# Masked cross attention: the row maxima move from two double banks to a ring of three single banks

## What was changed

In the masked layer the maxima take three banks of 500 elements in place of two of 2 x 500, and the scores four banks in place of three; the sum of banks stays eight. Each of the old double jobs becomes two fills of one bank, with one reduction over 500 elements each. Two fills follow the scores of every step but the last: wide ones ("pair") at even steps, narrow ones ("quad", "mid") at odd steps, where the weighted sums follow at once. The 64-row blocks are made as two matmuls of 32 rows. The transposes have a fill of their own ("none") at step 3; they shared the bank of a job at step 4. Layer 0 keeps its jobs, banks and order. The core of the diff:

```diff
-        PR, SR, MR = 12, 3, 2
+        PR, SR, MR = (12, 4, 3) if masked else (12, 3, 2)
...
-        mps = [a.ps(f"mps{n}", (128, 1024)) for n in range(MR)]
+        mps = [a.ps(f"mps{n}", (128, 512 if masked else 1024)) for n in range(MR)]
...
+        if masked:
+            fills = [("pair", 0, 0, 0), ("pair", 0, 0, 1), ("quad", 0, 0, 0), ("quad", 0, 1, 0),
+                     ("pair", 0, 1, 0), ("pair", 0, 1, 1), ("none", 0, 0, 0), ("quad", 0, 2, 0),
+                     ("pair", 0, 2, 0), ("pair", 0, 2, 1), ("mid", 0, 0, 0), ("mid", 0, 0, 1),
+                     ("pair", 1, 0, 0), ("pair", 1, 0, 1), ("mid", 0, 1, 0), ("mid", 0, 1, 1),
+                     ("pair", 1, 1, 0), ("pair", 1, 1, 1), ("mid", 0, 2, 0), ("mid", 0, 2, 1),
+                     ("pair", 1, 2, 0), ("pair", 1, 2, 1)]
+            special, offset = 6, 0
+            STEPS = [range(2 * k, 2 * k + 2) for k in range(11)] + [()]
...
+                    for s in ((s0,) if kind == "pair" else (0, 1)):
+                        first, row, n = (0, 0, 128) if kind == "pair" else (128, 64 * s, 64)
+                        step = 32 if masked and kind == "mid" else n
+                        for r in (0, 1) if side is None else (side,):
+                            b, a0, bank0 = base_of(r), stack_of(h, s, r), 512 * r if side is None else 0
+                            for c in range(0, n, step):
+                                mm = pe.matmul(mps[bank][row + c:row + c + step, bank0:bank0 + NP],
+                                               qst[ut][b:b + CR, a0, first + c:first + c + step],
+                                               kst[ut][b:b + CR, a0, keys(part)], start=True, stop=True)
...
-                        elif masked:
-                            jobs = range(k, min(k + 2, NJ)) if k % 2 == 0 else ()
...
+                        for f in ((special,) if k == 4 else ()) if last else STEPS[k]:
+                            n = ALL + h if last else fill_number(2 * w + 2 + h, f)
                             pe.wait_ge(m_red, n - MR + 1)
-                            mm = None if last else maximum_job(j, bank, it, ut, h, 2 * w + 2 + h)
-                            if j == JS:
-                                other = transposes(bank, 1 - h, None if last and h == 1 else o + 1,
+                            mm = None if last else maximum_fill(f, n % MR, it, ut, h, 2 * w + 2 + h)
+                            if f == special:
+                                other = transposes(n % MR, 1 - h, None if last and h == 1 else o + 1,
...
+                if masked:
+                    col = 2 * side + s if kind == "pair" else 4 + side if kind == "mid" else 6
+                    dst, src = mxp[h][:, col, part:part + 1], mps[bank][:, 0:NP]
```

More of the change, by code:

```diff
@@ L1347, in cross_attention @@
     MT = 4 * QG // 128
-    NJ, JS = 11, 4
+    JS = 4
     KD = 3 * HD
@@ L1397, in base_of, with fill_number @@
             return 0 if masked else 64 * r
-        def job(j):
-            if j < JS:
-                return ("pair", j // PT, j % PT)
-            if j == JS:
[L1406 to L1411, removed]
+        if masked:
[7 more added lines that the diff above has]
+            STEPS = [range(2 * k, 2 * k + 2) for k in range(11)] + [()]
+        else:
+            fills = [("pair", 0, 0, None), ("pair", 0, 1, None), ("pair", 0, 2, None), ("pair", 1, 0, None), ("quad", 0, 2, 1),
+                     ("quad", 0, 0, 2), ("pair", 1, 1, None), ("pair", 1, 2, None), ("mid", 0, 0, None), ("mid", 0, 1, None),
+                     ("mid", 0, 2, None)]
+            special, offset = JS, 512
+            STEPS = [(k,) for k in range(11)] + [()]
+        NF = len(fills)
+        def fill_number(t, f):
+            return NF * t + f - (1 if masked and (t > 0 or f > special) else 0)
+        ALL = fill_number(2 * B, 0)
         def load_kq(sp, n, u, h):
@@ L1455, in window @@
                 more = w < B - U
-                j0 = 2 * NJ * (w + 1)
-                sp.wait_ge(m_red, j0 + (0 if last else JS) + 1)
+                sp.wait_ge(m_red, ALL + 1 if last else fill_number(2 * w + 2, special) + 1)
                 maximum_out(u, 1)
@@ L1465, in window @@
                 if last:
-                    sp.wait_ge(m_red, j0 + 2)
+                    sp.wait_ge(m_red, ALL + 2)
                 else:
-                    sp.wait_ge(m_red, j0 + NJ + JS + 1)
+                    sp.wait_ge(m_red, fill_number(2 * w + 3, special) + 1)
                     maximum_out(1 - u, 0)
@@ L1475, in window @@
                     sp.dma_start(v[u][:, :], scr["v"][layer, w + 2]).then_inc(v_in[u], 16)
-            sp.wait_ge(m_red, NJ + JS + 1)
+            sp.wait_ge(m_red, fill_number(1, special) + 1)
             maximum_out(0, 0)
             windows(window)
-            sp.wait_ge(m_red, 2 * NJ * B + 3)
+            sp.wait_ge(m_red, ALL + 3)
             attention_out(B - 1, 1)
@@ L1489, in _, with maximum_fill @@
                 pe.wait_ge(mask_rows[0], 32)
-            def maximum_job(j, bank, it, ut, h, th):
-                kind, s0, part = job(j)
-                if j == 0:
+            def maximum_fill(f, bank, it, ut, h, th):
+                kind, s0, part, side = fills[f]
+                if f == 0:
                     pe.wait_ge(k_in[ut][h], KQ_IN * (it + 1))
-                if j == JS and not masked:
+                if kind == "quad" and not masked:
                     pe.wait_ge(qx_sb, th + 1)
@@ L1501, in keys @@
                     return slice(n * NP, (n + 1) * NP)
+                mm = None
                 if kind == "pair" or kind == "mid":
                     for s in ((s0,) if kind == "pair" else (0, 1)):
-                        cols, row, n = (slice(0, 128), 0, 128) if kind == "pair" else (slice(128, 192), 64 * s, 64)
-                        for r in range(2):
-                            b, a0 = base_of(r), stack_of(h, s, r)
-                            mm = pe.matmul(mps[bank][row:row + n, 512 * r:512 * r + NP], qst[ut][b:b + CR, a0, cols],
-                                           kst[ut][b:b + CR, a0, keys(part)], start=True, stop=True)
@@ new lines, in maximum_fill @@
+                if kind == "quad":
+                    for place, n in enumerate((part,) if masked else range(part, part + side)):
+                        for r in range(2):
+                            for s in range(2):
+                                row, a0 = 64 * r + 32 * s, stack_of(h, s, r)
+                                left = qst[ut][0:CR, a0, 192:224] if masked else qx[ut][:, h, s, 32 * r:32 * r + 32]
+                                mm = pe.matmul(mps[bank][row:row + 32, 512 * place:512 * place + NP], left,
+                                               kst[ut][0:CR if masked else 128, a0, keys(n)], start=True, stop=True)
@@ L1525, in transposes @@
                     pe.wait_ge(mneg_sb, t + 1)
-                    mm = pe.transpose(mps[bank][0:MT, 512:640], mneg[mneg_half][:, :], ident[:, :])
+                    mm = pe.transpose(mps[bank][0:MT, offset:offset + 128], mneg[mneg_half][:, :], ident[:, :])
                 if o is not None:
@@ L1529, in transposes @@
                     for jh in range(2):
-                        mm = pe.transpose(mps[bank][0:112, 640 + jh * 128:640 + (jh + 1) * 128],
+                        at = offset + 128 + jh * 128
+                        mm = pe.transpose(mps[bank][0:112, at:at + 128],
                                           osb[out_half][:, jh * 112:(jh + 1) * 112], ident[:, :])
@@ L1571, in window @@
                         scores(w, i, u, h, k)
-                        if last:
-                            jobs = (JS,) if k == JS else ()
-                        elif masked:
-                            jobs = range(k, min(k + 2, NJ)) if k % 2 == 0 else ()
[L1578 to L1582, removed]
+                        for f in ((special,) if k == 4 else ()) if last else STEPS[k]:
+                            n = ALL + h if last else fill_number(2 * w + 2 + h, f)
                             pe.wait_ge(m_red, n - MR + 1)
-                            mm = None if last else maximum_job(j, bank, it, ut, h, 2 * w + 2 + h)
-                            if j == JS:
-                                other = transposes(bank, 1 - h, None if last and h == 1 else o + 1,
+                            mm = None if last else maximum_fill(f, n % MR, it, ut, h, 2 * w + 2 + h)
+                            if f == special:
+                                other = transposes(n % MR, 1 - h, None if last and h == 1 else o + 1,
                                                    1 - h, None if first and h == 0 else o - 1)
@@ L1598, in _ @@
             for h in range(2):
[L1599 to L1603, removed]
+                for f in range(NF):
+                    if masked and h == 0 and f == special:
+                        continue
+                    n = fill_number(h, f)
+                    ge(pe, m_red, n - MR + 1)
```

(66 more changed lines are left out.)

## The computation

```python
query = (q @ w_q.T).reshape(b, n, 32, 16).transpose(0, 2, 1, 3).reshape(b, 8, 4, n, 16)
key = (k @ w_k.T).reshape(b, s, 8, 16).transpose(0, 2, 1, 3)
value = (v @ w_v.T).reshape(b, s, 8, 16).transpose(0, 2, 1, 3)
scores = jnp.einsum('bghnd,bgsd->bghns', query, key) / 16 ** 0.5
scores = jnp.where(mask, scores, jnp.finfo(scores.dtype).min)
attention = jax.nn.softmax(scores, axis=-1)
out = jnp.einsum('bghns,bgsd->bghnd', attention, value)
out = out.transpose(0, 3, 1, 2, 4).reshape(b, n, 512)
return out @ w_out.T
```

## The kernel as it stood

| what | value |
|---|---|
| time, median of 3 runs (lowest to highest) | 2322.26 us (2317.29 to 2327.99) |
| the profiled execution: its time, its span | 2325.24 us, 2323.3 us |
| busy in the span: TensorE, VectorE, ScalarE | 91%, 64%, 49% |
| 1900 to 2000 us, in the masked cross attention: TensorE, VectorE, ScalarE busy | 100.00, 79.47, 73.56 us |
| the same stretch: granted TensorE clock | 1.00 |
| reductions of maxima waiting for their matmuls, 1800 to 2100 us | 62.1 us in 111 waits |
| maximum matmuls of 128 and 64 rows waiting for a reduction, 1800 to 2100 us | 10.3 us in 36 waits |
| exp waiting for scores, 1800 to 2100 us | 75.6 us in 184 waits |

### Its profile

The page is one execution under the profiler, slowest core; times in us unless marked ns, Lnnn a source line. Parts: engine busy times, 40 slices in busy tenths (PEclk is TensorE's granted clock), DMA queues, the critical chain, the costliest instruction groups (busy, mean ns, idle before and its releaser), DMA issues. The chain is left out here.

```text
span 2323.3 us, 53274 instructions
## 1 busy us (share of the span) xinstructions
PE 2123.4 (91%) x22522; PEld 1243.5 (54%) x22522; DVE 1477.9 (64%) x2223; ACT 1132.1 (49%) x2351; POOL 53.5 (2%) x109
## 2 busy tenths in 40 slices
PE   7999999999997899999996999998599999999977
PEld 4667666667675233333334677666335555555543
DVE  4553543543542899999952666665478787877636
ACT  3433433433432488888880122221147777777731
POOL 0000000000000000000000000000000000000000
PEclk9999999999999699999997999999779999999987
DMA  7664654555443344445312221110233434243110
GB/s 262 232 151 150 214 175 137 187 172 174 158 147 109 80 94 106 127 104 132 86 33 80 44 61 24 26 20 13 49 61 71 99 72 81 56 96 88 41 38 32
DMA packets 149807, 236.92 MB, mean 102 GB/s; under 512 B 77482, under 2 KB 91618, under 8 KB 149570
## 3 DMA queue, kind: packets, MB, share of 16 engines
q1 hardware_dynamic: 149570, 233.53, 37.2%
HBM read 151.50 MB, written 79.07 MB: 99 GB/s over the span
## 5 line engine op out<-in xcount | busy, mean ns | idle before, releaser
L1633 ACT ACTIVATE xa_p<-xa_sps 128x448 f32<-128x448 f32 (+1 forms) x1536 | 751.5, 542 | 268.8 <-PE xa_sps L1561 252.8
L1657 DVE TENSOR_REDUCE xa_mxp<-xa_mps 128x2 f32<-128x1000 f32 (+1 forms) x704 | 779.5, 1146 | 161.5 <-PE xa_mps L1508 126.9
L1547 PE MATMUL xa_ops<-xa_p,xa_v 128*32 128x224 f32 (+1 forms) x4608 | 317.5, 363 | 3.7 <-issue 0.4
L215 PE MATMUL kv_vps<-kv_whi,kv_chi 128*128 128x256 f16 (+1 forms) x768 | 212.3, 276 | 0.7 <-ACT kv_vout L251 0.4
L215 PE MATMUL kv_vps<-kv_wlo,kv_chi 128*128 128x256 f16 (+1 forms) x768 | 211.9, 276 | 0.0
L215 PE MATMUL kv_vps<-kv_whi,kv_clo 128*128 128x256 f16 (+1 forms) x768 | 211.8, 276 | 0.0
L289 DVE SCALAR_TENSOR_TENSOR kv_klo<-kv_kps,kv_khi 128x500 f16<-128x500 f32 x96 | 65.0, 678 | 219.4 <-ACT kv_khi L242 219.4
L1561 PE MATMUL xa_sps<-xa_qst,xa_kst 50*128 50x224 f16 (+3 forms) x1536 | 177.6, 262 | 10.1 <-ACT xa_p L1633 7.9
L1561 PE MATMUL xa_sps<-fw_qst,fw_kst 50*128 50x224 f16 (+3 forms) x1536 | 180.6, 265 | 3.5 <-ACT xa_p L1633 3.3
L242 ACT ACTIVATE kv_khi<-kv_kps 128x500 f16<-128x500 f32 x96 | 56.4, 587 | 250.6 <-PE kv_kps L205 249.5
L1508 PE MATMUL xa_mps<-fw_kst,fw_qst 48*128 48x500 f16 (+3 forms) x768 | 143.9, 410 | 37.0 <-PEq L43 26.4
(11 more groups left out here) (172 smaller groups left out, 2642.0 us busy)
## 6 DMA issues: line engine op xcount, KB each, us to landing
kv_ctx<-in_ctxT SPq DMA_DIRECT2D x64, 750.0 KB, 8.8
scr_v<-kv_vout SPq DMA_DIRECT2D x32, 824.0 KB, 5.8
scr_k<-kv_khi SPq DMA_DIRECT2D x64, 375.0 KB
xa_v<-scr_v SPq DMA_DIRECT2D x24, 824.0 KB, 4.9
scr_k<-kv_klo SPq DMA_DIRECT2D x32, 375.0 KB
fw_kst<-scr_k SPq DMA_DIRECT2D x32, 281.2 KB, 4.8
xa_kst<-scr_k SPq DMA_DIRECT2D x32, 281.2 KB, 4.4
fw_kst<-scr_k SPq DMA_DIRECT2D x16, 562.5 KB, 6.1
```

The costliest lines, as they stand in the source:

```text
L215: mm = pe.matmul(self.vps[m % self.NB][0:rows, 0:256], c[:, k, m * CH:m * CH + rows], w[:, k, 256:512], start=(t == 0 and k == 0), stop=(t ...
L1547: mm = pe.matmul(ops[32 * c:32 * c + 32, 0:QG], v[u][0:n, (k * G + 4 * h + c) * VS:(k * G + 4 * h + c) * VS + 32], p[0:n, unit % PR, s * Q ...
L1633: nc.scalar.activation(p[0:rows, n % PR, :], sps[n % SR][0:rows, 0:QP], ACT.Exp).then_inc(p_sb, 1)
L1657: return nc.vector.tensor_reduce(dst, src, AX.X, ALU.max)
```

## A guess before measuring

The prediction took TensorE to set the pace in the masked cross attention: 2322 us, less 21 for shorter halves, plus 5 for added VectorE work, gives about 2306 us, range 2288 to 2332.

## Measured

The kernel now needs 1.2% less time.

| | time, us (lowest to highest) | ratio to before, 95% interval |
|---|---|---|
| before | 2322.76 (2317.29 to 2327.99), 4 runs | |
| after | 2293.06 (2291.71 to 2297.60), 4 runs | 0.9881 [0.9861, 0.9901] |

A forecast was written before the change was run, and what follows sets the result against it.

The forecast's parts named there:

- the fourth score bank: Masked layer's score steps: lets the short even steps run ahead of ScalarE; no microseconds given.
- the extra narrow blocks: Masked cross attention: narrow matmuls between wide scores cost about 0.23 us a block beyond streaming; the change removes them.
- 15.65 us per half: Half window of masked cross attention: falls from 16.32 us by 0.67, about 21 us over some 31 halves.
- the pair with the transposes: Pair of score steps with 32-row jobs and transposes, masked layer: from 3.16 to about 3.0 us.
- 5 us for VectorE: Masked layer: loss charged for added VectorE work, 3 us over the halves plus 2 us for the first maxima.
- tight banks: Steady halves of the masked layer: three single banks leave little slack, 0.1 us lost per half, 3 us in all.
- the opening: Maxima at the start of the masked layer, paced by VectorE: 2 us lost.
- 1.6 us more VectorE time into a half: Reductions per half: ten of 1194 ns become twenty of 678; VectorE busy from about 13.0 to at most 14.6 us.
- The strongest way to slower: Masked layer: TensorE waits for a bank in six odd steps, some 0.25 us each; about 2347 us; slower 0.14.
- the forecast rate: Masked layer's half windows: 0.67 us gained in each of some 31 halves.

## Looking back

### Why the prediction was right in its direction and too small in its size

The main cause: in the steady halves TensorE sets the pace, and the change takes narrow maximum matmuls, which cost about 0.25 us a block where wide matmuls stand on both sides, and puts them straight ahead of the weighted sums, all as matmuls of 32 rows, the width of the sums. A half window fell from 16.32 to 15.42 us. That works only together with the fourth score bank, which the ring of three single banks makes room for. The new order with the old banks took 16.46 us per half and 2326.42 us; the changed kernel with three score banks 16.46 and 2331.89; the new banks with the narrow maxima between wide matmuls again 16.70 and 2330.80. Each of these is slower than the kernel before (2322.75 us), and place and bank together took 2293.06. With the 64-row blocks left as matmuls of 64 rows in the new place it was 15.84 and 2308.43, so about half of the gain hangs on the equal width.

The Trainium skill, on the page "TensorEngine Tiling (Array Packing)", section "Tiling Modes", says that a change of the tiling mode, not only of the tile, drains TensorE. The trace agrees: moving a narrow block from the sums to a place between wide matmuls added 0.25 us to the pair with the same matmuls in it, of which about 0.03 was a wait for a maximum bank.

- The prediction took the stage to be bound by TensorE and the gain to be the extra narrow blocks. This held. It forecast 16 us of gain, and 29.7 were measured; the next terms carry most of the difference.
- It forecast 15.65 us per half, 0.67 less, and got 0.90; in 28 halves that is 6.4 us. The term that was mis-sized is the pair with the transposes, put at about 3.0 us; it took 2.71. Before, this pair held two stretches of 32-row matmuls, one on each side of the transposes and both apart from the sums. The prediction took off 0.16 us for it, less than one such block (0.25).
- It charged 5 us for VectorE: 3 for tight banks and 2 for the opening, the maxima ahead of the first exp. Neither came. From the first maximum matmul to the first exp the opening took 29.36 us before (1675.01 to 1704.37) and 29.40 after (1677.70 to 1707.10). The wait of TensorE's maximum matmuls for VectorE in 300 us fell from 10.3 to 3.5 us.
- It put 1.6 us more VectorE time into a half, at most; 88.68 of 100 us busy in halves of 15.42 us is 13.7, against 79.47 and 16.32, which is 13.0: 0.7 more. The mean of one reduction (678 ns) holds a part that overlaps with the next one, as back to back they start 0.59 us apart, so a sum of means counts it twice. The strongest way to slower, a wait for a maximum bank in each of six odd steps, rested on this and did not come; it also counted one step too many, as fills follow only five of the odd steps.
- It gave the fourth score bank one sentence and no microseconds. This is the step that was most wrong, though in the outcome it shows only in the last three halves, of which two have no maxima: they fell from 43.1 to 36.2 us, 6.9 us where the forecast rate gives 2.0, and take 43.1 again with three score banks. In the steady halves the gain stands only because the bank is there: without it the two score steps of a pair start 1.00 us apart in place of 0.82, 1.04 us per half, more than the 0.90 gained. Before, two wide jobs stood between them, 1.29 us apart, which hid the wait for exp:

```profile
1905.48 0.56 PE L1561 MATMUL xa_sps<-fw_qst,fw_kst 106*128 106x224 f16 x4
...
1906.77 0.55 PE L1561 MATMUL xa_sps<-fw_qst,fw_kst 106*128 106x224 f16 x4
```

Putting the narrow work with the sums shortens that distance and so needs the bank.

The fourth score bank taken back alone costs 38.8 us (2331.89 less 2293.06), more than the whole gain of 29.7: a part of a change can be worth more than all of it where the other part would lose without it.

### What to carry to other kernels

Put narrow matmuls next to other narrow ones of the same width, and look what the move does to the distance between the matmuls that feed another engine: where it falls below the time after which that engine frees the bank (here 0.82 against 1.00 us), a bank more is part of the change and not an extra. Price a chain of equal instructions by the distance of their starts in a run without waits, not by the mean length of one. And when two parts of a change seem to help in their own right, run each without the other before crediting either.

### What was not expected of the hardware

Splitting a reduction over 2 x 500 elements in PSUM into two cost VectorE less than the mean lengths say. VectorE's timeline of the kernel before, ahead of the first exp; the second row, from a narrower window, begins with the second reduction of the first:

```profile
1681.79 8.17 DVE L1657 TENSOR_REDUCE xa_mxp<-xa_mps 128x2 f32<-128x1000 f32 x7 [0.55 <-PE xa_mps L1516]
...
1682.91 7.05 DVE L1657 TENSOR_REDUCE xa_mxp<-xa_mps 128x2 f32<-128x1000 f32 x6
```

And of the kernel after:

```profile
1678.31 12.97 DVE L1671 TENSOR_REDUCE xa_mxp<-xa_mps 128x1 f32<-128x500 f32 x22 [10.56 <-PE xa_mps L1525]
```

The second double reduction starts 1.12 us after the first (1681.79 to 1682.91), though one lasts 1.19 us in the mean. The seven in 8.17 us come to 1.17 each, as some of them start only at the end of the one before. The 22 single ones in 12.97 us come to 0.59 each, so two take 1.18. The split thus costs about 0.06 us per pair against the double ones at their closest, and nothing against their average here; the means of one, 1194 and 671 ns, would have made it 0.15 us more for each pair. At 0.06 us, ten pairs per half make 0.6, near the 0.7 us by which VectorE's busy time per half grew (13.0 to 13.7). This is shown where the next operand is already there and the results are written to other places; a reduction that has to wait for its operand has nothing to overlap with.
